# Moving ten adjacency blocks behind the mixing matrix in a graph-layer kernel

## Chip, core and metric

One core of a Trainium2 chip runs the whole kernel as one program. The metric is the device time of one execution in microseconds, lower is better. The kernel before takes 1739.46 us (median of three runs, 1737.73 to 1744.86).

## What is computed

The reference is one layer of a graph transformer on 1250 nodes of width 1024 with 20000 edges, followed by a mixture of experts:

```
xn = layernorm(x)
gnn = segment_sum(norm * (xn @ W.T + b)[col], row)     # edges and self loops
kv  = einsum("shd,she->hde", xn @ Wk.T, xn @ Wv.T)      # 16 heads of 64
mix = (einsum("shd,hde->she", xn @ Wq.T, kv) / 8) @ Wo.T
x1  = x + gnn + mix
out = x1 + experts(layernorm(x1))                       # top 4 of 8, and a shared one
```

The kernel uses that the linear attention has no softmax: `mix = xn @ M` with one 1024 x 1024 mixing matrix M made of W_q, kv and W_o. The edges become a dense matrix of adjacency counts, which is later multiplied with the features.

## The kernel before

All large products take float32 operands split in two parts, a high one (ACT converts) and a low one (DVE or POOL subtracts), and are computed as three matmuls each (`mm3`, lines 115 to 117). The program is a row of phases with a barrier between them. The first, `project_kv`, normalizes x, computes kv and sorts the edges into 79 pairs of chunks of 128 edges; by target node they fall into ten blocks of 128 nodes, and most blocks touch nine pairs. The change lies wholly in the second, `mixing_and_adjacency`. The third, `features_and_aggregate`, multiplies xn with W (here W_g), counts degrees and aggregates.

The second phase does two things that need nothing of each other:

- **The mixing matrix.** `products()` multiplies kv with W_o, eight slices j, two halves each. The slices of W_o go through a ring of three (`WB`): ACT converts (`wo_high`), DVE subtracts the even ones and POOL the odd ones, then ACT and DVE split the result into `matrix_hi` and `matrix_lo`. Then come eight strips, `m_rows(c)`: each is 48 matmuls of 128x512 for 128 rows of M, with a slice of W_q that SP loads (line 629) when the strip two before is done, ACT converts (line 702) and POOL subtracts (line 671). ACT copies each strip out, SP stores it (line 631).
- **The adjacency counts.** For block n, DVE makes a `self_row` (line 837), masks the edges of the block (lines 840 and 841), and then builds for each pair of chunks two one-hot rows of 640 sources (line 847), into a ring of eight pairs (`HOT`). Targets 640 apart share a row by a weight of 4096 (`FOLD`, `STEP`). PE's `adjacency(n)` reads the block's bounds into registers (lines 609 and 610), adds the self row (line 916), loops over the pairs with four matmuls of 256 or 384 columns each (line 923), and closes with two matmuls on zeros (line 927). ACT copies the sums out (`counts`, line 721), DVE takes the two counts apart (`decode`, lines 823 and 827), ACT writes the upper one (`counts_high`, line 728) and SP stores the block (line 623).

After the strips the buffers of W_q and W_o are free, and W_g of the next phase is loaded (line 644), converted by ACT in eight parts (line 129) and subtracted by POOL (line 679).

The order of all this is written out by hand, once for each engine. Before the change PE does blocks 0 and 1, the products, strips 0 and 1, then block and strip in turn for 2 to 5, block 6, strips 6 and 7, and blocks 7, 8 and 9. The orders of DVE, ACT and SP follow. Two dependences matter: PE's pair waits for its rows, DVE's rows wait for a free place in the ring,

```
dve.wait_ge(hot_used, done + 1)     # a place in the ring, line 845
pe.wait_ge(hot_ready, done + 1)     # the pair's rows, line 920
```

and each engine takes its instructions strictly in the order written.

Of the kernel before, what the change touches and what calls it, by code (L numbers as in the profile page):

```python
# [21 lines left out]
NT = N // T  # L22
C = D // P
# [101 lines left out]
def split(nc, act, dve, raw, hi, lo, raw_in, raw_value, hi_done, lo_done, n):  # L125

    if act is not None:
        act.wait_ge(raw_in, raw_value)
        nc.scalar.copy(hi, raw).then_inc(hi_done, 1)
    if dve is not None:  # L130
        dve.wait_ge(hi_done, n + 1)
        nc.vector.tensor_tensor(lo, raw, hi.bitcast(F32), ALU.subtract).then_inc(lo_done, 1)
# [413 lines left out]
def mixing_and_adjacency(nc, io, scr):  # L546

    with Phase(nc) as ctx:
# [64 lines left out]
        @block.sync  # L613
        def _(sp):
            for j in range(C):
                sp.dma_start(wo_raw[:, j, :], wo[j]).then_inc(o_in[j], 16)
            for b in range(2):
                sp.dma_start(by_block(m_buf, b), wq[:, :, b * P:(b + 1) * P]).then_inc(q_in[b], 16)

            def store_adjacency(n):  # L620
                sp.wait_ge(high_done, n + 1)
                sp.wait_ge(low_done, n + 1)
                sp.dma_start(scr["AT_hi"][:, :, n, :].rearrange("t p i -> p t i"),
                             hi[:, n % 2, :].bitcast(F32).rearrange("p (t i) -> p t i", i=T)).then_inc(at_out[n], 16)

            def rows_of(c):
                if c + 2 < C:
                    sp.wait_ge(m_mm, 2 * c + 2)
                    sp.dma_start(by_block(w_raw, c % 2), wq[:, :, (c + 2) * P:(c + 3) * P]).then_inc(q_in[c % 2], 16)
                sp.wait_ge(m_done, 2 * c + 2)  # L630
                sp.dma_start(scr["M"][c, :, :], m_buf[:, c % 2, :]).then_inc(m_out[c % 2], 16)

            store_adjacency(0)
            store_adjacency(1)
            rows_of(0)
            rows_of(1)
            for c in range(2, C - 2):
                store_adjacency(c)
                rows_of(c)
            store_adjacency(C - 2)  # L640
            rows_of(C - 2)
            sp.wait_ge(m_mm, 2 * C)
            for c in range(C):
                sp.dma_start(wg_raw[:, c, :], wg[c]).then_inc(g_in[c], 16)
            for b in range(2):
                load_tile(sp, scr["xT_hi_ring"][:, b, :].bitcast(F32), scr["xT_hi"], b, scr["x_first"][b])
                load_tile(sp, scr["xT_lo_ring"][:, b, :].bitcast(F32), scr["xT_lo"], b, scr["x_first"][b])
            rows_of(C - 1)
            for n in range(C - 1, NT):
                store_adjacency(n)  # L650
            for b in range(2):
                sp.wait_ge(m_out[b], 8 * C)
            wide = wide_counts(sp, scr)
            with sp.If(wide > 0):
                for n in range(NT):
                    sp.wait_ge(at_out[n], 16)
                for n in range(NT):
                    sp.wait_ge(w_high, n + 1)
                    sp.wait_ge(w_low, n + 1)
                    for name, t in (("AT_hi", hi[:, 0, :]), ("AT_lo", wide_lo[:, :])):  # L660
                        sp.dma_start(scr[name][:, :, n, :].rearrange("t p i -> p t i"), t.bitcast(F32).rearrange("p (t i) -> p t i", i=T)).then_inc(w_out, 16)
                    sp.wait_ge(w_out, 32 * n + 32)
# [19 lines left out]
        def _(act):  # L682
# [28 lines left out]
            def rows_of(c):  # L711
                m_copy(c)
                if c + 2 < C:
                    q_high(c + 2)

            def counts(n):
                act.wait_ge(acc_done, n + 1)
                if n >= 2:
                    act.wait_ge(low_done, n - 1)
                for k, (a, z) in enumerate(FOLDED):  # L720
                    i = nc.scalar.copy(whole[:, n % 2, a:z], acc[n % 2][k][:, 0:z - a])
                i.then_inc(whole_done, 1)

            def counts_high(n):
                act.wait_ge(upper_done, n + 1)
                if n >= 2:
                    act.wait_ge(at_out[n - 2], 16)
                nc.scalar.copy(hi[:, n % 2, FOLD:N], upper[:, :]).then_inc(high_done, 1)

            for j in range(WB):  # L730
                wo_high(j)
            counts(0)
            counts(1)
            counts_high(0)
            counts_high(1)
            for j in range(C):
                product_high(j)
                if j + WB < C:
# [2 lines left out]
                q_high(b, m_buf)  # L741
            rows_of(0)
            rows_of(1)
            for c in range(2, C - 2):
                counts(c)
                counts_high(c)
                rows_of(c)
            counts(C - 2)
            counts_high(C - 2)
            rows_of(C - 2)  # L750
            rows_of(C - 1)
            act.wait_ge(m_mm, 2 * C)
            for c in range(4):
                split(nc, act, None, wg_raw[:, c, :], scr["matrix_hi"][:, c, :], None, g_in[c], 16, g_hi_done, None, c)
            counts(C - 1)
            for c in range(4, C):
                split(nc, act, None, wg_raw[:, c, :], scr["matrix_hi"][:, c, :], None, g_in[c], 16, g_hi_done, None, c)
            counts_high(C - 1)
            counts(C)
            counts_high(C)  # L760
            counts(C + 1)
            counts_high(C + 1)
            wide = wide_counts(act, scr)
            with act.If(wide > 0):
                for n in range(NT):
# [13 lines left out]
        def _(dve):  # L779
# [49 lines left out]
            with dve.register("p2_dve_taken") as taken:  # L829
# [18 lines left out]
                        i.then_inc(hot_ready, 1)  # L848
                        dve.reg_add(taken, taken, 1)

                block_rows(0)
                for j in range(WB):
                    wo_low(j)
                block_rows(1)
                decode(0)
                decode(1)
                for j in range(C):
                    product_low(j)
                    wo_low(j + WB)
                for b in range(2):  # L860
                    low(m_buf[:, b, :], b, q_hi_done, b + 1, q_lo_done)
                for n in range(2, C - 1):
                    block_rows(n)
                    decode(n)
                block_rows(C - 1)
                block_rows(C)
                decode(C - 1)
                block_rows(C + 1)
                decode(C)
                decode(C + 1)  # L870

            wide = wide_counts(dve, scr)
            with dve.If(wide > 0):
# [6 lines left out]
                for n in range(NT):  # L880
                    link(nc.vector.tensor_scalar(wide_place[:, :], dst[:, :], -float(n * T), None, ALU.add))
                    with dve.Fori(0, NPAIR) as p:
                        for j in range(2):
                            c = dve.snap(2 * p + j)
# [17 lines left out]
        def _(pe):  # L902
# [3 lines left out]
            with pe.register("p2_pe_taken") as taken:  # L906
# [44 lines left out]
                            m = mm3(pe, pm[h][:, :], by_block(w_hi, c % 2)[:, j, :], by_block(w_lo, c % 2)[:, j, :], kvo_hi[:, j, half(h)], kvo_lo[:, j, half(h)], j == 0, j == C - 1)  # L951
                        m.then_inc(m_mm, 1)

                adjacency(0)
                adjacency(1)
                products()
                m_rows(0)
                m_rows(1)
                for c in range(2, C - 2):
                    adjacency(c)  # L960
                    m_rows(c)
                adjacency(C - 2)
                m_rows(C - 2)
                m_rows(C - 1)
                adjacency(C - 1)
                adjacency(C)
                adjacency(C + 1)

            wide = wide_counts(pe, scr)
            with pe.If(wide > 0):  # L970
# [1230 lines left out]
```

## Time and profile before

| | us |
|---|---|
| median of three runs | 1739.46 (1737.73 to 1744.86) |
| profiled execution | 1743.19, span 1741.40 |
| PE busy | 1601.4 (92%) |
| DVE busy | 734.6 (42%) |
| ACT busy | 453.9 (26%) |
| POOL busy | 268.1 (15%) |
| second phase, PE from block 0 to the end of block 9 | 233.06 to 453.14 |
| first matmul of the third phase | 463.55 |

The page divides the span into 40 slices; the second phase is the part from slice 6 to slice 11, where PE's busy share and its granted clock dip. Times in all rows count from the start of the profiled span. In a timeline each row is one instruction or a run of like ones: start, length, engine, line, operation, output and inputs, count, and in brackets the idle time before it with what ended it. "PEld" is PE's weight load, which comes ahead of each matmul.

### The profile page before, as it was taken

The numbers are of one execution on the slowest core, as the hardware profiler recorded it, in microseconds if no ns is written. First come the engines' busy times: TensorE is split into PE (matmuls) and PEld (weight loads), VectorE is DVE, ScalarE is ACT, GpSimd is POOL, SyncE is SP. The second block draws the span as 40 slices with busy tenths as digits, with TensorE's granted clock in tenths as the row PEclk, the third lists the DMA queues.
The fourth block names the chain that finished last, engine by engine and source line by source line (L and its number), as shares of the span: only waits on it lengthen the run. The fifth ranks groups of instructions, "written<-read, shape, count | busy, mean of one in ns | idle before, by whom it ended". The sixth has DMA issues, their size and how long they took to land. (4 is left out here: it accounts for less than half of the span.)

```text
span 1741.4 us, 23342 instructions
## 1 busy us (share of the span) xinstructions
PE 1601.4 (92%) x7648; PEld 1299.3 (75%) x7649; DVE 734.6 (42%) x1521; ACT 453.9 (26%) x868; POOL 268.1 (15%) x456
## 2 busy tenths in 40 slices
PE   6999948897699999999996999999999999999996
PEld 5878826664488787887774788888888888888884
DVE  8455865446333221654465324242333333242521
ACT  3331114122011200233334214241323232241411
POOL 3211102114000000000000122222121212222221
PEclk9999969998799999999998999999999999999998
DMA  7401131324243755523243426253444535253222
GB/s 286 177 25 40 34 121 59 99 79 184 74 158 133 277 184 168 190 97 110 97 153 114 169 60 191 64 165 99 110 134 104 160 86 174 60 173 80 51 52 60
DMA packets 77902, 211.05 MB, mean 121 GB/s; under 512 B 7032, under 2 KB 30328, under 8 KB 77840
## 3 DMA queue, kind: packets, MB, share of 16 engines
q1 hardware_dynamic: 63696, 160.88, 25.8%
q0 software_dynamic: 14144, 49.36, 12.6%
q8 instruction: 37, 0.61, 0.1%
q14 instruction: 25, 0.20, 0.0%
HBM read 152.76 MB, written 59.51 MB: 122 GB/s over the span
## 5 line engine op out<-in xcount | busy, mean ns | idle before, releaser
L2017 DVE TENSOR_TENSOR p_a<-p_sg,p_u 128x512 f32<-128x512 f32 x43 | 29.6, 687 | 342.5 <-PE p_u L117 342.5
L115 PE MATMUL p_y<-p_d_hi,p_aT_lo 128*128 128x512 f32 x364 | 147.3, 405 | 1.9 <-DVE p_aT_lo L2027 1.4
L115 PE MATMUL p_g<-p_gu_hi,p_xT_lo 128*128 128x512 f32 x344 | 140.5, 408 | 5.4 <-DVE p_gu_lo L2001 3.5
L117 PE MATMUL p_y<-p_d_hi,p_aT_hi 128*128 128x512 f32 x364 | 142.7, 392 | 0.0
L116 PE MATMUL p_y<-p_d_lo,p_aT_hi 128*128 128x512 f32 x364 | 142.3, 391 | 0.0
L117 PE MATMUL p_g<-p_gu_hi,p_xT_hi 128*128 128x512 f32 x344 | 135.2, 393 | 0.0
L116 PE MATMUL p_g<-p_gu_lo,p_xT_hi 128*128 128x512 f32 x344 | 134.7, 392 | 0.0
L117 PE MATMUL p_u<-p_gu_hi,p_xT_hi 128*128 128x512 f32 x344 | 134.0, 389 | 0.0
L115 PE MATMUL p_u<-p_gu_hi,p_xT_lo 128*128 128x512 f32 x344 | 133.9, 389 | 0.0
L116 PE MATMUL p_u<-p_gu_lo,p_xT_hi 128*128 128x512 f32 x344 | 133.9, 389 | 0.0
L79 POOL TENSOR_TENSOR spare<-spare 1x1 f32<-1x1 f32 x213 | 39.0, 183 | 560.9 <-DMA out_x<-p_y,p_to 218.7
L77 ACT COPY spare<-spare 1x1 f32<-1x1 f32 x116 | 21.9, 189 | 363.0 <-PE p_g L117 164.0
L1954 ACT CAST p_xT_hi<-p_xT 128x512 fp32r<-128x512 f32 x88 | 47.4, 588 | 238.5 <-PE p_xT L2059 238.5
L847 DVE TENSOR_SCALAR p_row<-p_nodes,p_src,p_masked 128x640 f16 x176 | 87.4, 543 | 45.5 <-PE p_acc L923 32.2
L923 PE MATMUL p_acc<-p_row,col 128*128 x352 | 69.4, 331 | 30.7 <-issue 15.6
L2023 DVE TENSOR_SCALAR p_y<-p_y,row_weights 128x512 f32<-128x512 f32 x43 | 32.2, 749 | 153.8 <-PE p_y L117 146.7
L923 PEld LDWEIGHTS p_acc<-p_row,col 128*128 x352 | 35.2, 100 | 65.2 <-issue 50.9
L115 PEld LDWEIGHTS p_g<-p_gu_hi,p_xT_lo 128*128 128x128 f32 x344 | 64.9, 189 | 23.1 <-DVE p_gu_lo L2001 6.1
L117 PEld LDWEIGHTS p_y<-p_d_hi,p_aT_hi 128*128 128x128 f32 x364 | 68.6, 188 | 15.1
L115 PEld LDWEIGHTS p_y<-p_d_hi,p_aT_lo 128*128 128x128 f32 x364 | 68.7, 189 | 14.8 <-DVE p_aT_lo L2027 1.6
L1924 POOL DMA_INDIRECT out_x<-p_y,p_to x43 | 75.1, 1748 | 25.8 <-issue 25.8
L116 PEld LDWEIGHTS p_y<-p_d_lo,p_aT_hi 128*128 128x128 f32 x364 | 68.9, 189 | 12.6
(350 smaller groups left out, 3497.5 us busy)
## 6 DMA issues: line engine op xcount, KB each, us to landing
gu_raw<-in_gate_up SPq DMA_DIRECT2D x64, 512.0 KB, 6.2
d_raw<-in_down SPq DMA_DIRECT2D x32, 512.0 KB, 6.6
p_x<-in_x SPq DMA_DIRECT2D x20, 512.0 KB, 5.1
xT_hi_ring<-xT_hi SPq DMA_DIRECT2D x20, 512.0 KB, 4.7
xT_lo_ring<-xT_lo SPq DMA_DIRECT2D x20, 512.0 KB, 5.6
AT_hi<-p_hi SPq DMA_DIRECT2D x10, 640.0 KB, 3.7
p_deg_at<-AT_hi SPq DMA_DIRECT2D x10, 640.0 KB, 4.0
p_at_hi<-AT_hi SPq DMA_DIRECT2D x10, 640.0 KB, 4.6
```

Source lines behind the costliest of these rows:

```text
L77: return self.nc.scalar.copy(at, zero)
L79: return self.nc.gpsimd.tensor_tensor(at, zero, zero, ALU.add)
L115: pe.matmul(out, lhs_lo, rhs_hi, start=start, stop=False)
L116: pe.matmul(out, lhs_hi, rhs_lo, start=False, stop=False)
L117: return pe.matmul(out, lhs_hi, rhs_hi, start=False, stop=stop)
L847: i = nc.vector.tensor_scalar(pick(row, at, j), nodes[:, :], src2[:, bass.ds(p, 1), j], masked2[:, bass.ds(p, 1), j], ALU.is_equal, ALU.mult)
L923: m = pe.matmul(a[k][:, 0:z - s], pick(col, p, j), pick(row, at, j)[:, s:z], start=False, stop=False)
L1924: pool.indirect_dma_start(out=out, out_offset=bass.IndirectOffsetOnAxis(ap=to_cell[:, 0:1].bitcast(U32), axis=0), in_=y[:, :], in_offset=N ...
L1954: nc.scalar.copy(xT_hi[:, h * HALF:(h + 1) * HALF], pxT[h][:, :]).then_inc(xT_hi_done, 1)
L2017: nc.vector.tensor_tensor(a[:, :], sg[:, :], pu[:, :], ALU.mult).then_inc(a_done, 1)
L2023: nc.vector.tensor_scalar(y[:, HALF:D], py[1][:, :], scr["row_weights"][:, bass.ds(slot, 1)], None, ALU.mult).then_inc(y_dve, 1)
```

## The change

The order is rewritten on PE, ACT, DVE and SP; no computation, buffer or size changes. PE now does the products, all eight strips, and then the ten blocks. DVE does its subtractions first and then builds rows, each block's counts being decoded behind the next block's rows. ACT does all strips, then for each block the counts, the upper counts and one part of the split of W_g. SP stores all counts at the end. POOL's order is the same; what it waits for comes at other times.

```diff
@@ -630,15 +630,8 @@
                 sp.wait_ge(m_done, 2 * c + 2)
                 sp.dma_start(scr["M"][c, :, :], m_buf[:, c % 2, :]).then_inc(m_out[c % 2], 16)
 
-            store_adjacency(0)
-            store_adjacency(1)
-            rows_of(0)
-            rows_of(1)
-            for c in range(2, C - 2):
-                store_adjacency(c)
+            for c in range(C - 1):
                 rows_of(c)
-            store_adjacency(C - 2)
-            rows_of(C - 2)
             sp.wait_ge(m_mm, 2 * C)
             for c in range(C):
                 sp.dma_start(wg_raw[:, c, :], wg[c]).then_inc(g_in[c], 16)
@@ -646,7 +639,7 @@
                 load_tile(sp, scr["xT_hi_ring"][:, b, :].bitcast(F32), scr["xT_hi"], b, scr["x_first"][b])
                 load_tile(sp, scr["xT_lo_ring"][:, b, :].bitcast(F32), scr["xT_lo"], b, scr["x_first"][b])
             rows_of(C - 1)
-            for n in range(C - 1, NT):
+            for n in range(NT):
                 store_adjacency(n)
             for b in range(2):
                 sp.wait_ge(m_out[b], 8 * C)
@@ -729,10 +722,6 @@
 
             for j in range(WB):
                 wo_high(j)
-            counts(0)
-            counts(1)
-            counts_high(0)
-            counts_high(1)
             for j in range(C):
                 product_high(j)
                 if j + WB < C:
@@ -741,25 +730,14 @@
                 q_high(b, m_buf)
             rows_of(0)
             rows_of(1)
-            for c in range(2, C - 2):
-                counts(c)
-                counts_high(c)
+            for c in range(2, C):
                 rows_of(c)
-            counts(C - 2)
-            counts_high(C - 2)
-            rows_of(C - 2)
-            rows_of(C - 1)
             act.wait_ge(m_mm, 2 * C)
-            for c in range(4):
-                split(nc, act, None, wg_raw[:, c, :], scr["matrix_hi"][:, c, :], None, g_in[c], 16, g_hi_done, None, c)
-            counts(C - 1)
-            for c in range(4, C):
-                split(nc, act, None, wg_raw[:, c, :], scr["matrix_hi"][:, c, :], None, g_in[c], 16, g_hi_done, None, c)
-            counts_high(C - 1)
-            counts(C)
-            counts_high(C)
-            counts(C + 1)
-            counts_high(C + 1)
+            for n in range(NT):
+                counts(n)
+                counts_high(n)
+                if n < C:
+                    split(nc, act, None, wg_raw[:, n, :], scr["matrix_hi"][:, n, :], None, g_in[n], 16, g_hi_done, None, n)
             wide = wide_counts(act, scr)
             with act.If(wide > 0):
                 for n in range(NT):
@@ -848,26 +826,18 @@
                         i.then_inc(hot_ready, 1)
                         dve.reg_add(taken, taken, 1)
 
-                block_rows(0)
                 for j in range(WB):
                     wo_low(j)
-                block_rows(1)
-                decode(0)
-                decode(1)
                 for j in range(C):
                     product_low(j)
                     wo_low(j + WB)
                 for b in range(2):
                     low(m_buf[:, b, :], b, q_hi_done, b + 1, q_lo_done)
-                for n in range(2, C - 1):
+                block_rows(0)
+                for n in range(1, NT):
                     block_rows(n)
-                    decode(n)
-                block_rows(C - 1)
-                block_rows(C)
-                decode(C - 1)
-                block_rows(C + 1)
-                decode(C)
-                decode(C + 1)
+                    decode(n - 1)
+                decode(NT - 1)
 
             wide = wide_counts(dve, scr)
             with dve.If(wide > 0):
@@ -951,20 +921,11 @@
                             m = mm3(pe, pm[h][:, :], by_block(w_hi, c % 2)[:, j, :], by_block(w_lo, c % 2)[:, j, :], kvo_hi[:, j, half(h)], kvo_lo[:, j, half(h)], j == 0, j == C - 1)
                         m.then_inc(m_mm, 1)
 
-                adjacency(0)
-                adjacency(1)
                 products()
-                m_rows(0)
-                m_rows(1)
-                for c in range(2, C - 2):
-                    adjacency(c)
+                for c in range(C):
                     m_rows(c)
-                adjacency(C - 2)
-                m_rows(C - 2)
-                m_rows(C - 1)
-                adjacency(C - 1)
-                adjacency(C)
-                adjacency(C + 1)
+                for n in range(NT):
+                    adjacency(n)
 
             wide = wide_counts(pe, scr)
             with pe.If(wide > 0):
```

In the rows of the built programs below, ISA stands for register and semaphore instructions, `x2` for two alike in a row.

PE at the end of an adjacency block, before: block 2, with the last matmuls of its loop, and what follows.

```order
L923 MATMUL p_acc<-p_row,col 128x384
L925 ISA
L917 COMPARE_AND_BRANCH
L927 MATMUL p_acc<-zero 128x2 x2
L115 MATMUL p_m<-matrix_hi,p_w_lo 128x512
L116 MATMUL p_m<-matrix_lo,p_w_hi 128x512
L117 MATMUL p_m<-matrix_hi,p_w_hi 128x512
```

The same place after the change, at the end of block 0 (lines are some 30 lower).

```order
L893 MATMUL p_acc<-p_row,col 128x384
L895 ISA
L887 COMPARE_AND_BRANCH
L897 MATMUL p_acc<-zero 128x2 x2
L609 TENSOR_LOAD bounds
L609 ISA x2
L610 TENSOR_LOAD bounds
L610 ISA x2
L886 MATMUL p_acc<-p_self_row,p_eye 128x256
```

Where a strip's 48 matmuls followed, the next block's bounds and self row follow.

ACT at the end of the phase, before: the last copies of strips, the split of W_g in two groups of four, and the counts of blocks 7 to 9.

```order
L709 COPY p_m<-p_m 128x512 x4
L129 CAST matrix_hi<-matrix_raw 128x1024 x4
L721 CAST p_whole<-p_acc 128x256
L721 CAST p_whole<-p_acc 128x384
L129 CAST matrix_hi<-matrix_raw 128x1024 x4
L728 CAST p_hi<-p_upper 128x640
```

After the change, the last copies of strips and the first two blocks.

```order
L702 COPY p_m<-p_m 128x512 x4
L714 CAST p_whole<-p_acc 128x256
L714 CAST p_whole<-p_acc 128x384
L721 CAST p_hi<-p_upper 128x640
L129 CAST matrix_hi<-matrix_raw 128x1024
L714 CAST p_whole<-p_acc 128x256
L714 CAST p_whole<-p_acc 128x384
```

The split of W_g, and with it POOL's eight subtractions, is taken apart into single parts, each behind a block's upper counts.

## Rows read from the trace of the kernel before

**Rows 1.** Table of stretches: length, busy us by engine, granted PE clock, DMA, GB/s.
```profile
233.06:259.03 25.97, 16.72 (x76) 7.42 (x77) 19.90 (x43) 2.33 (x4) 2.34 (x1) 0.79 0.39 137
259.03:278.51 19.48, 12.78 (x50) 8.44 (x49) 15.70 (x22) 16.91 (x27) 7.17 (x3) 1.00 0.23 68
278.51:411.06 132.55, 123.66 (x584) 91.28 (x585) 55.89 (x135) 22.48 (x36) 14.12 (x6) 0.99 0.24 77
411.06:420.60 9.54, 7.32 (x45) 4.09 (x44) 6.65 (x9) 4.77 (x5) 4.32 (x2) 1.00 0.87 336
420.60:442.70 22.10, 9.95 (x40) 4.16 (x40) 21.04 (x24) 5.26 (x7) 14.73 (x7) 0.61 0.47 181
442.70:453.14 10.44, 8.12 (x33) 3.32 (x32) 6.44 (x16) 1.48 (x3) 0.00 (x0) 0.67 0.29 87
```

**Rows 2.** PE's weight loads, block 1: start, length, group, idle before and its releaser.
```profile
246.10 0.11 PEld L927 LDWEIGHTS p_acc<-zero 128*128 128x128 bf16 x2 [0.16 <-issue]
...
248.05 0.67 PEld L923 LDWEIGHTS p_acc<-p_row,col 128*128 x4 [0.51 <-issue]
...
258.89 0.11 PEld L927 LDWEIGHTS p_acc<-zero 128*128 128x128 bf16 x2 [0.17 <-issue]
```

**Rows 3.** The same view, block 2 behind strip 1.
```profile
302.60 2.16 PEld L923 LDWEIGHTS p_acc<-p_row,col 128*128 x16
...
305.03 0.53 PEld L923 LDWEIGHTS p_acc<-p_row,col 128*128 x4 [0.26 <-issue]
...
310.54 0.11 PEld L927 LDWEIGHTS p_acc<-zero 128*128 128x128 bf16 x2 [0.16 <-issue]
```

**Rows 4.** SP's timeline: loads of W_q slices 2, 3 and 7.
```profile
291.47 0.38 SPq L629 DMA_DIRECT2D p_w_raw<-in_wq  x1
...
302.67 0.37 SPq L629 DMA_DIRECT2D p_w_raw<-in_wq  x1
...
380.57 0.37 SPq L629 DMA_DIRECT2D p_w_raw<-in_wq  x1
```

**Rows 5.** PE's weight loads, end of block 8 and block 9.
```profile
442.51 0.11 PEld L927 LDWEIGHTS p_acc<-zero 128*128 128x128 bf16 x2 [0.16 <-issue]
...
444.97 0.53 PEld L923 LDWEIGHTS p_acc<-p_row,col 128*128 x4 [0.36 <-issue]
...
452.93 0.11 PEld L927 LDWEIGHTS p_acc<-zero 128*128 128x128 bf16 x2 [0.16 <-issue]
```

**Rows 6.** POOL's timeline: two subtractions for W_o, then the eight for W_g.
```profile
233.68 2.34 POOL L671 TENSOR_TENSOR p_w_lo<-matrix_raw,p_w_hi 128x1024 fp32r<-128x1024 f32 x1 [5.70 <-ACT p_w_hi L129]
...
263.85 2.38 POOL L671 TENSOR_TENSOR p_w_lo<-matrix_raw,p_w_hi 128x1024 fp32r<-128x1024 f32 x1 [27.83 <-ACT p_w_hi L129]
...
416.28 19.05 POOL L679 TENSOR_TENSOR matrix_lo<-matrix_raw,matrix_hi 128x1024 fp32r<-128x1024 f32 x8 [27.88 <-ACT matrix_hi L129]
```

**Rows 7.** DVE's timeline: row builds, one decode, two kinds of subtraction for W_o.
```profile
243.20 2.35 DVE L812 TENSOR_TENSOR p_w_lo<-matrix_raw,p_w_hi 128x1024 fp32r<-128x1024 f32 x2
...
246.97 8.18 DVE L847 TENSOR_SCALAR p_row<-p_nodes,p_src,p_masked 128x640 f16 x18 [0.52 <-DVE p_masked L841]
...
265.72 1.59 DVE L812 TENSOR_TENSOR p_w_lo<-matrix_raw,p_w_hi 128x1024 fp32r<-128x1024 f32 x1
...
311.56 0.49 DVE L823 TENSOR_SCALAR p_upper<-p_whole 128x640 int32<-128x640 int32 x1 [6.98 <-ACT p_whole L721]
...
314.88 7.24 DVE L847 TENSOR_SCALAR p_row<-p_nodes,p_src,p_masked 128x640 f16 x16 [0.52 <-DVE p_masked L841]
...
416.50 22.57 DVE L847 TENSOR_SCALAR p_row<-p_nodes,p_src,p_masked 128x640 f16 x18 [0.52 <-DVE p_masked L841]
```

**Rows 8.** The page's costliest groups: all row builds of the ten blocks.
```profile
L847 DVE TENSOR_SCALAR p_row<-p_nodes,p_src,p_masked 128x640 f16 x176 | 87.4, 543 | 45.5 <-PE p_acc L923 32.2
```

**Rows 9.** ACT's timeline: high counts of block 1, and slice 3 of W_q.
```profile
261.13 0.73 ACT L728 CAST p_hi<-p_upper 128x640 fp32r<-128x640 int32 x1 [0.62 <-DVE p_upper L823]
...
307.04 1.04 ACT L702 CAST p_w_hi<-p_w_raw 128x1024 fp32r<-128x1024 f32 x1 [3.79 <-DMA p_w_raw<-in_wq]
```

## Prediction, written before the changed kernel was run

> **What bounds the kernel now.** I read the page's busy shares first, then a table of the stage cut at its turning points, then the timelines of the engines inside it. The table of stretches [rows 1] is the map. PE owns the end of this stage nearly everywhere: while strips and blocks 2 to 6 alternate it is busy 123.66 of 132.55 us. The two stretches in which blocks stand alone are different: 16.72 of 25.97 us for blocks 0 and 1, and 9.95 of 22.10 us for block 8. So a block's length is not its matmul time, and the question is what a block costs in each surrounding.
>
> Three kinds of block are in the trace.
> - *Alone, behind another block* [rows 2]: block 1. From the closing weight load of block 0 to that of block 1 pass 12.79 us: 1.95 us until the first pair of chunks is loaded, then 10.84 us for nine pairs, 1.2 us each.
> - *Behind a strip* [rows 3]: the first four pairs take 2.43 us together (0.6 each), and the other five 5.51 (1.1 each). The strip was still computing when PE's instruction stream had come to the block, so bounds, loop entry and four pairs were waiting ready behind it. SP's loads of the next strip [rows 4] give the cost: two strips with no block between are 11.20 us apart, strip and block 19.475 (four periods in 77.90 us), so a block behind a strip costs 8.28 us.
> - *Alone, with little of its rows ready* [rows 5]: block 9 has 2.46 us before the first pair and 7.96 for seven pairs. The granted clock there was 0.67 of 2.4 GHz on the mean [rows 1], and the pace per pair is the same as at full clock. So it is not the matmul rate that sets the pace; what is left is the loop, eleven instructions of which four are matmuls.
>
> Block 8 is a fourth kind, a hole: 22.10 us [rows 1]. POOL makes eight subtractions for W_g back to back, 19.05 us [rows 6], and DVE's 18 row builds take 22.57 us in its shadow, where 18 take 8.18 us elsewhere [rows 7]. PE waits for rows.
>
> **The change, part by part.** It removes and adds no instruction of weight; it moves all ten blocks behind strip 7.
>
> *Leaves.* Blocks 0 and 1 at the front, 25.97 us [rows 1]; blocks 2 to 6 between strips, 5 x 8.28 = 41.4 us [rows 4]; blocks 7, 8 and 9 at the end, 9.54 + 22.10 + 10.44 = 42.08 us [rows 1]. Together 109.45 us.
>
> *Arrives.* Only block 0 still follows a strip. It has eight pairs (176 row builds [rows 8] are 88 pairs; by the DVE timeline nine in each of blocks 1 to 6 and 8, ten in 7, seven in 9): 8.28 - 1.2 = 7.1 us. Blocks 1 to 6 and 8 stand alone. Between 12.79 us measured [rows 2] and block 9 with two pairs added but the shorter entry (1.95 + 7.96 + 2.4 = 12.31) [rows 2, 5] I take 12.6: 7 x 12.6 = 88.2. Block 7 with one pair more: 13.8. Block 9 as measured: 10.4. Together 119.5 us, so **+10 us** against what leaves. Put another way: five blocks lose the 4.3 us a strip gave each, blocks 0, 1 and 9 stay as they are, and closing the hole of block 8 gives back 9.5.
>
> *The front.* The products with W_o, which came at 259.03, start as soon as the first parts of W_o are split. The second is taken up at 233.68 by POOL [rows 6], and its 2.34 us were covered by block 0, which began at 233.06 [rows 1]. They are bare now, and the first products do not have the full clock yet (granted 0.79 on the mean in this stretch, 1.00 in the next) [rows 1]. Against that, ACT's conversion of block 1's counts at 261.13 no longer stands ahead of the first copies of products [rows 9]. Worst case is the whole 2.34 us, best case -1. I take **+1**.
>
> *Strips alone.* A strip needs its W_q slice loaded, split by ACT and subtracted by POOL while the one before computes. Slice 3 is asked for at 302.67, ACT takes it at 307.04 for 1.04 us [rows 9], POOL needs 2.4 [rows 6]: ready 7.9 us after the request. The cover is now one strip, 11.2 us [rows 4], so 3.3 us remain and I cost it at nothing. If the load came later than that, each microsecond would be paid up to six times.
>
> *POOL's W_g subtractions.* They no longer come in one burst: ACT now splits one part after each block's counts, so eight of the ten blocks carry one of 2.4 us. DVE is near PE's pace then. Its cycle is 3.32 us from the decode at 311.56 to the first row at 314.88 [rows 7] and 8.18 us for nine pairs, 11.5 against PE's 12.6. A subtraction starts about 0.5 + 0.7 + 1.0 = 2.3 us behind the decode (shift on DVE, ACT's two copies), which is right ahead of the rows. If only the rows wait for it, DVE loses some 1.5 us a block (13.0); if it also holds up the masking op ahead of them, 2.3 us (13.8). Over 12.6 that is 0.4 to 1.2 us a block, against a lead of 3 to 5 us that the ring of eight pairs gives at the start. Following it through the ten blocks, PE loses nothing in the first case, and some 5.5 us from block 6 on in the second. I take **+2**. SP's stores of counts and the loads of W_g and xT move with it, and end long before the last block, as does ACT.
>
> Sum: 10 + 1 + 2 = **+13 us**. The profiled execution took 1743.19 us, 3.7 above the median 1739.46; it would become 1756, and against the median I predict **1752.5 us**.
>
> **A rule beside the row.** Which of POOL's cases holds is not shown for rows alone: one DVE subtraction with two SBUF operands, begun at 265.72 while POOL ran from 263.85 to 266.23, took 1.59 us where such a one takes 1.18 (2.35 for two) [rows 6, 7]. So ops with two SBUF inputs wait too, and the masking op is one. The Trainium skill, SBUF — State Buffer, section Who interferes with whom, states it as a rule: VectorE instructions in a two-port performance mode, or with two SBUF inputs, contend with GpSimd for one port pair, and who begins first keeps it for its whole instruction. By that rule the sum would be 11 + 5.5; the trace agrees as far as this one op goes.
>
> **Rivals.**
> 1. *DVE becomes the bound.* Every subtraction stops masking and rows alike, PE waits from block 6 on: 11 + 5.5 = +16.5, and +20 if entries are as long as block 9's. For it: the rows stretched to 22.57 us. Against: the ring's lead, and single subtractions instead of a burst. It is also what the rule of the Trainium skill named above would bring. 1756 to 1760; chance 0.14.
> 2. *The block's entry disappears.* Ten blocks in a row are one long instruction stream; if PE's stream reaches the next block's bounds while the last pairs compute, the 1.95 us entry of nine blocks shrinks to the 0.3 it has behind a strip: 9 x 1.6 = -15, sum -2, no change, about 1738. Against: from block 0 to block 1 it did not [rows 2], although rows were being built ahead. It decides as soon as entries are under 1 us. Chance 0.11.
> 3. *Faster: pairs come at 0.6 us.* If it is ready rows, not the strip's cover, that let four pairs go at 0.6 us, nine blocks save 4 x 0.6 each, 21.6 us: -9, about 1731. It decides if PE starts a block with four or more pairs built and needs no strip. Against: in block 1 DVE was ahead of PE (8.18 us of building against 10.84) and the pace stayed 1.2 [rows 2, 7]. Chance 0.05.
>
> **How the numbers follow.** The forecast as it stands has 0.70. Its own edges: solo blocks at 12.3 (-2), no DVE loss (-2), front -1 (-2) give +7; with the runs' own spread below the median, 1744. At the top, rival 1 with its long entries, 1760, and 1 for the front: 1761. Rivals 2 and 3 stay outside. About 0.5% (8.7 us) is what a measurement of this kernel can tell from no change. Slower: the forecast but for its lower edge, 0.65, and rival 1's 0.14: 0.79. Within: that edge 0.05 and rival 2: 0.16. Faster: 0.05.
>
> **What would show it.** Right: eight strips 11.2 us apart with no gap; strip 0 some 25 us earlier, at about 253.5; one block of about 7 us, then closing weight loads 12 to 13 us apart; the stage's last block ending about 466 instead of 453. DVE's rows show one stretched op or a late masking op in blocks 2 to 9 and PE waits for rows, if at all, late. Wrong: entries under 1 us, pairs under 1 us apart deep inside the run of blocks, strips farther apart than 11.5 us, or a change of more than 3 us outside this stage.

## The result, and the profile after

The changed kernel takes **1753.02 us** (median of five runs, 1751.8 to 1756.27); the kernel before took 1739.46. The ratio is 1.0076, 95% interval [1.0056, 1.0096]: slower by 13.6 us, where 13 us were predicted. The profiled execution of the changed kernel took 1752.72 us, its span is 1751.0.

Two lines of its page: the busy times, and the row builds that answer to [rows 8] (line 847 is now line 825).

```profile
PE 1610.4 (92%) x7648; PEld 1302.4 (74%) x7649; DVE 734.4 (42%) x1521; ACT 454.0 (26%) x868; POOL 268.3 (15%) x456
...
L825 DVE TENSOR_SCALAR p_row<-p_nodes,p_src,p_masked 128x640 f16 x176 | 70.6, 444 | 97.8 <-PE p_acc L893 83.8
```

The same 176 row builds take 444 ns each instead of 543, so 17 us of stretched rows are gone. DVE's total is unchanged all the same (734.4 against 734.6): something else on DVE has become longer by about as much.

The table of stretches of the new order, columns as in [rows 1]: the strips, block 0, block 1 and block 6.

```profile
252.32:343.42 91.10, 91.10 (x385) 73.06 (x385) 9.39 (x23) 15.11 (x21) 14.42 (x6) 0.98 0.23 75
343.42:350.42 7.00, 5.53 (x35) 3.21 (x35) 4.97 (x13) 0.59 (x1) 0.00 (x0) 1.00 0.80 295
350.42:362.45 12.03, 7.27 (x41) 3.66 (x40) 9.15 (x18) 2.43 (x4) 2.37 (x1) 1.00 1.01 395
...
411.29:426.76 15.47, 9.94 (x41) 4.05 (x41) 13.02 (x26) 3.08 (x5) 3.58 (x2) 0.67 0.20 64
```

The strips are dense, 91.10 of 91.10 us. Block 0, still behind a strip, takes 7.00 us, block 1 alone 12.03. Block 6 takes 15.47: here the order pays for something more.

SP's timeline: the first loads of the phase, then the loads of W_q, of which the first and the last of six are shown.

```profile
225.97 4.04 SPq L616 DMA_DIRECT2D matrix_raw<-in_woT  x8
...
265.21 0.37 SPq L629 DMA_DIRECT2D p_w_raw<-in_wq  x1
...
321.21 0.37 SPq L629 DMA_DIRECT2D p_w_raw<-in_wq  x1
```

Five periods in 56.00 us are 11.20 us each, as two strips with no block between had in [rows 4]: the strips lose nothing by standing alone. In this execution the phase begins at 225.97 and strip 0 at 252.32, 26.35 us later. Before it began at 227.20 and strip 0 at 278.51 [rows 1], 51.31 us later. Strip 0 is 24.96 us earlier, counted from the phase's start.

PE's weight loads through the ten blocks. A row on `zero` closes a block, a row on `p_row` behind one on `p_self_row` is the next block's first pair.

```profile
343.54 2.16 PEld L893 LDWEIGHTS p_acc<-p_row,col 128*128 x16
...
350.42 0.11 PEld L897 LDWEIGHTS p_acc<-zero 128*128 128x128 bf16 x2 [0.15 <-issue]
351.74 0.11 PEld L886 LDWEIGHTS p_acc<-p_self_row,p_eye 128*128 128x128 bf16 x2 [1.21 <-issue]
352.25 0.54 PEld L893 LDWEIGHTS p_acc<-p_row,col 128*128 x4 [0.39 <-issue]
...
362.45 0.11 PEld L897 LDWEIGHTS p_acc<-zero 128*128 128x128 bf16 x2 [0.16 <-issue]
...
364.38 0.56 PEld L893 LDWEIGHTS p_acc<-p_row,col 128*128 x4 [0.36 <-issue]
...
398.91 0.11 PEld L897 LDWEIGHTS p_acc<-zero 128*128 128x128 bf16 x2 [0.16 <-issue]
...
401.06 0.54 PEld L893 LDWEIGHTS p_acc<-p_row,col 128*128 x4 [0.58 <-issue]
...
411.29 0.11 PEld L897 LDWEIGHTS p_acc<-zero 128*128 128x128 bf16 x2 [0.15 <-issue]
...
416.30 0.42 PEld L893 LDWEIGHTS p_acc<-p_row,col 128*128 x3 [3.24 <-issue]
...
426.76 0.11 PEld L897 LDWEIGHTS p_acc<-zero 128*128 128x128 bf16 x2 [0.20 <-issue]
...
441.19 0.11 PEld L897 LDWEIGHTS p_acc<-zero 128*128 128x128 bf16 x2 [0.15 <-issue]
...
454.33 0.11 PEld L897 LDWEIGHTS p_acc<-zero 128*128 128x128 bf16 x2 [0.15 <-issue]
...
465.34 0.11 PEld L897 LDWEIGHTS p_acc<-zero 128*128 128x128 bf16 x2 [0.15 <-issue]
```

Block 0 has the four quick pairs that a block behind a strip has [rows 3] (16 weight loads in 2.16 us), every later block has the long entry (350.42 to 352.25, 362.45 to 364.38) and no quick pairs. Blocks 1 to 4 close 12.0 to 12.2 us apart (48.49 us for four), block 5 12.38, and from block 6 on 15.47, 14.43 (ten pairs), 13.14 and 11.01 (seven pairs).

Why block 6: DVE's timeline, then POOL's, in the same stretch.

```profile
344.74 7.24 DVE L825 TENSOR_SCALAR p_row<-p_nodes,p_src,p_masked 128x640 f16 x16 [80.44 <-PE p_acc L893]
...
356.18 0.32 DVE L818 SCALAR_TENSOR_TENSOR p_masked<-e_dst,p_weight 128x158 f32<-128x158 f32 x1
356.53 2.35 DVE L819 SCALAR_TENSOR_TENSOR p_masked<-e_dst,p_masked 128x158 f32<-128x158 f32 x1
359.38 8.15 DVE L825 TENSOR_SCALAR p_row<-p_nodes,p_src,p_masked 128x640 f16 x18 [0.51 <-PE p_acc L893]
...
386.19 8.15 DVE L825 TENSOR_SCALAR p_row<-p_nodes,p_src,p_masked 128x640 f16 x18 [0.51 <-DVE p_masked L819]
...
399.98 0.80 DVE L825 TENSOR_SCALAR p_row<-p_nodes,p_src,p_masked 128x640 f16 x2 [0.90 <-DVE p_masked L819]
...
402.34 0.80 DVE L825 TENSOR_SCALAR p_row<-p_nodes,p_src,p_masked 128x640 f16 x2 [0.34 <-issue]
...
409.13 0.80 DVE L825 TENSOR_SCALAR p_row<-p_nodes,p_src,p_masked 128x640 f16 x2 [0.33 <-PE p_acc L893]
...
412.34 2.35 DVE L819 SCALAR_TENSOR_TENSOR p_masked<-e_dst,p_masked 128x158 f32<-128x158 f32 x1
415.21 8.17 DVE L825 TENSOR_SCALAR p_row<-p_nodes,p_src,p_masked 128x640 f16 x18 [0.52 <-DVE p_masked L819]
```

```profile
356.32 2.37 POOL L672 TENSOR_TENSOR matrix_lo<-matrix_raw,matrix_hi 128x1024 fp32r<-128x1024 f32 x1 [27.21 <-ACT matrix_hi L129]
...
412.12 2.39 POOL L672 TENSOR_TENSOR matrix_lo<-matrix_raw,matrix_hi 128x1024 fp32r<-128x1024 f32 x1 [13.23 <-ACT matrix_hi L129]
```

The second masking op (line 819) takes 2.35 us where its neighbour of the same size takes 0.32, and each time it begins inside one of POOL's eight subtractions: here 0.21 us behind POOL's start, at 356.53, and it ends at 358.88, 0.19 us behind POOL's end at 358.69. So DVE's cycle is 13.40 us (359.38 to 386.19 is two), against PE's 12.15. DVE's first rows are 5.0 us ahead of PE's first pair in block 2 (359.38 against 364.38), 1.1 us in block 5 (399.98 against 401.06), and in block 6 PE's loads stand idle for 3.24 us before the first pair. From there on PE goes at DVE's pace: its first pairs of blocks 6 and 7 are 13.41 us apart (416.30 and 429.71).

The last step into block 6 is larger than the others, and not by POOL alone. In block 5 DVE's pairs of rows come 1.13 us apart instead of 0.91, so that its 18 rows take 9.95 us (399.98 to 409.93) instead of 8.15, and from the rows of block 5 to those of block 6 pass 15.23 us instead of 13.40. By this count some 1.8 us of what PE waits for in block 6 are these slow rows.

### The profile page after: what moved, and what is told of

It reads as the page before. It is cut to its first block and busy times, and to the rows that moved or that the text cites. A ratio compares the mean times of both kernels' runs of the same rounds, so it can differ in the third digit from the quotient of the medians.

```text
span 1751.0 us, 23342 instructions
## 1 busy us (share of the span) xinstructions
PE 1610.4 (92%) x7648; PEld 1302.4 (74%) x7649; DVE 734.4 (42%) x1521; ACT 454.0 (26%) x868; POOL 268.3 (15%) x456
## 3 DMA queue, kind: packets, MB, share of 16 engines
q0 software_dynamic: 14144, 49.36, 12.6%
## 5 line engine op out<-in xcount | busy, mean ns | idle before, releaser
L825 DVE TENSOR_SCALAR p_row<-p_nodes,p_src,p_masked 128x640 f16 x176 | 70.6, 444 | 97.8 <-PE p_acc L893 83.8
L893 PE MATMUL p_acc<-p_row,col 128*128 x352 | 76.9, 348 | 26.4 <-issue 14.2
L116 PEld LDWEIGHTS p_y<-p_d_lo,p_aT_hi 128*128 128x128 f32 x364 | 68.6, 189 | 12.6
```

The lines of the kernel that those rows point to most:

```text
L116: pe.matmul(out, lhs_hi, rhs_lo, start=False, stop=False)
L825: i = nc.vector.tensor_scalar(pick(row, at, j), nodes[:, :], src2[:, bass.ds(p, 1), j], masked2[:, bass.ds(p, 1), j], ALU.is_equal, ALU.mult)
L893: m = pe.matmul(a[k][:, 0:z - s], pick(col, p, j), pick(row, at, j)[:, s:z], start=False, stop=False)
```

## The experiments

Ratios below are to executions of the kernel before that were taken together with each of these runs (their medians are 1741.8 and 1741.43 us), and differences in us follow the ratios.

The theory after reading this: the order itself costs what a strip no longer gives to five blocks, less the hole of block 8; and POOL's subtractions, which had made that hole, now cost PE some 7 us by way of the masking op. The rival: PE's loop or entry is longer late in the run of blocks for reasons of its own, and POOL's subtractions beside the masking op are only a coincidence.

**The changed kernel without POOL's subtractions of W_g.** ScalarE writes zeros to `matrix_lo` instead, in the place where it splits the part, so the low part of W_g is missing from the result.

```diff
-            for c in range(C):
-                pool.wait_ge(g_hi_done, c + 1)
-                nc.gpsimd.tensor_tensor(scr["matrix_lo"][:, c, :], wg_raw[:, c, :], ...
...
+                    act.wait_ge(g_hi_done, n + 1)
+                    nc.scalar.mul(scr["matrix_lo"][:, n, :], scr["matrix_hi"][:, n, :].bitcast(F32), 0.0).then_inc(g_lo_done, 1)
```

> The order after the change, with POOL's eight subtractions for W_g left out: ACT writes zeros there instead (1 us each, on an engine that waits most of this stage), so the low part of W_g is missing from the result. Theory: the changed kernel pays for two things, PE's own pace in blocks that stand alone, and the wait of DVE's second masking op for each subtraction (2.35 instead of 0.32 us), which makes DVE the slower engine from block 5 on. From the closing loads, blocks 2 to 5 take about 12.1 us, so blocks 1 to 9 would take 7 x 12.1 + 13.3 + 9.7 = 107.9 instead of 114.9: 7 us less, 1746. Rival: PE's late waits come from something else, rows that are slow in themselves or the start-up of each block; then nothing changes, 1753.

Measured: 1746.61 us, ratio to the kernel before 1.0035 [1.0024, 1.0046]. Against the changed kernel's 1.0076 that is 0.41%, 7.1 us, with some 4 us either way by the two intervals. The masking op by tile: in the changed kernel, then without the subtractions (the columns are minimum, median and maximum in ns, first and last start).

```profile
L819 DVE SCALAR_TENSOR_TENSOR p_masked<-e_dst,p_masked x8: 2346/2347/2351, 356.5 to 453.5; 128x158 f32<-128x158 f32 x8
```

```profile
L818 DVE SCALAR_TENSOR_TENSOR p_masked<-e_dst,p_masked x8: 324/324/324, 356.7 to 442.8; 128x158 f32<-128x158 f32 x8
```

And PE's closing weight loads of this run, blocks 4 to 8:

```profile
398.72 0.11 PEld L896 LDWEIGHTS p_acc<-zero 128*128 128x128 bf16 x2 [0.16 <-issue]
...
410.91 0.11 PEld L896 LDWEIGHTS p_acc<-zero 128*128 128x128 bf16 x2 [0.20 <-issue]
...
423.32 0.11 PEld L896 LDWEIGHTS p_acc<-zero 128*128 128x128 bf16 x2 [0.15 <-issue]
...
436.65 0.11 PEld L896 LDWEIGHTS p_acc<-zero 128*128 128x128 bf16 x2 [0.15 <-issue]
...
448.78 0.11 PEld L896 LDWEIGHTS p_acc<-zero 128*128 128x128 bf16 x2 [0.15 <-issue]
```

Blocks 5 to 8 take 12.19, 12.41, 13.33 and 12.13 us, where the changed kernel has 12.38, 15.47, 14.43 and 13.14. Blocks 1 to 9 take 108.45 us instead of 114.92. The theory holds; PE's loop has no late slowness of its own. The slow rows of block 5 are in this run too (394.02 to 403.98), but DVE is 6.6 us ahead of PE there (394.02 against 400.64), and they cost nothing. So of the 6.5 us that separate the two traces some 1.8, by estimate, are time that the slow rows take in both runs and that PE feels only where the subtractions have used up DVE's lead.

**The kernel before without them**, the same edit at ACT's two places.

> The order before, with the same eight subtractions left out (zeros from ACT, low part of W_g missing). Theory: block 8 was 22.1 us long only because POOL's burst held up DVE's rows; without it 12.1, so 10 us less than before: 1729.5, and the two orders without subtractions lie 16.5 apart, the price of PE's pace alone. Rival: block 8's rows were slow because of the loads of W_g and xT that land at that time; then no change, 1739.5.

Measured: 1732.52 us, ratio 0.9941 [0.9927, 0.9955], 10.3 us less than the kernel before. PE's closing weight loads of blocks 7 and 8:

```profile
422.42 0.11 PEld L928 LDWEIGHTS p_acc<-zero 128*128 128x128 bf16 x2 [0.16 <-issue]
...
434.69 0.11 PEld L928 LDWEIGHTS p_acc<-zero 128*128 128x128 bf16 x2 [0.16 <-issue]
```

Block 8 closes 12.27 us behind block 7, where it took 22.10 [rows 1]. So the hole was POOL's burst, and not the loads of W_g and xT, which still land there. Without subtractions the two orders are 1.0035 - 0.9941 = 0.94% apart, 16.4 us, with some 3 us either way. That is the price of the order alone. The changed kernel's 0.76% can be split into this 0.94%, plus the 0.41% that its subtractions cost, less the 0.59% that they cost before; the split adds up by construction and is no check.

The two profiled executions are a check of a rougher kind. From the phase's first load to the first matmul of the features they take 243.43 and 230.40 us, only 13.0 apart. But in this execution of the old order block 0's masking op, too, began behind a subtraction of POOL (for W_o, 231.45 behind 231.11) and took 2.35 us, and strip 0 began 53.84 us behind the first load instead of 51.31. By parts the order alone comes to 16.8: 6.97 us for block 0 and 108.45 for blocks 1 to 9 arrive in the run without subtractions, 99.62 leave (109.45 with 12.27 for block 8 in place of 22.10), and the front adds 1. In the trace of the kernel before, block 0's masking op ended 0.09 us ahead of that subtraction (233.59 against 233.68) and took 0.32.

**A block behind every strip.** The opposite of the change: blocks 0 and 1 go from the front to behind strips 0 and 1, and only 8 and 9 stand alone.

```diff
-                adjacency(0)
-                adjacency(1)
                 products()
-                m_rows(0)
-                m_rows(1)
-                for c in range(2, C - 2):
-                    adjacency(c)
+                for c in range(C):
                     m_rows(c)
...
+                    adjacency(c)
```

> The order before with one difference: blocks 0 and 1 do not stand at the front but behind strips 0 and 1, so that blocks 0 to 7 each follow the strip of their number, and blocks 8 and 9 end the stage as before. Theory: a block behind a strip costs 8.3 us whatever its number, because PE's instruction stream runs ahead under the strip; the front loses 25.97 us, blocks 0 and 1 come back at 7.1 and 8.3, the bare start of the products costs 1: 9.6 us less than before, 1730. Rival: blocks 0 and 1 cover the loading and splitting of W_o, and a block costs the same 12 to 13 us anywhere once its rows must be built: no change within 3 us, 1737 to 1742.

Measured: 1730.38 us, ratio 0.9934 [0.9921, 0.9948], 11.5 us less. PE's weight loads of block 0 behind strip 0, and then of block 7's end and block 8's:

```profile
264.61 2.16 PEld L904 LDWEIGHTS p_acc<-p_row,col 128*128 x16
...
271.46 0.11 PEld L908 LDWEIGHTS p_acc<-zero 128*128 128x128 bf16 x2 [0.15 <-issue]
...
409.14 0.11 PEld L908 LDWEIGHTS p_acc<-zero 128*128 128x128 bf16 x2 [0.16 <-issue]
411.07 0.53 PEld L904 LDWEIGHTS p_acc<-p_row,col 128*128 x4 [0.39 <-issue]
414.62 0.67 PEld L904 LDWEIGHTS p_acc<-p_row,col 128*128 x4 [3.02 <-issue]
...
430.88 0.11 PEld L908 LDWEIGHTS p_acc<-zero 128*128 128x128 bf16 x2 [0.16 <-issue]
```

Block 0 gets its four quick pairs as soon as it stands behind a strip (264.61, 2.16 us for four), and closes 6.85 us later; alone at the front it took 13.04 us from 233.06 to 246.10 [rows 1, 2], of which 3.8 lie ahead of its first pair at 236.87, since DVE had only begun with its rows. Block 1 is the cleaner case: 7.91 us behind strip 1 (283.00 to 290.91), 12.79 alone [rows 2]. The theory holds, with 11.5 us won where 9.6 were expected, and what a strip gives a block is confirmed from the other side. The hole of block 8 is still there, 21.74 us.

**The subtractions at another moment.** In the changed kernel ACT splits its part of W_g directly behind the block's first counts, ahead of the upper counts, so that POOL begins some 4 us earlier and meets DVE's rows instead of the masking op.

```diff
                 counts(n)
-                counts_high(n)
                 if n < C:
                     split(nc, act, None, wg_raw[:, n, :], ...
+                counts_high(n)
```

> The order after the change, but ACT converts a part of W_g directly after a block's counts, before the upper counts, so POOL's subtraction starts about 2 us after PE closes a block, while DVE builds rows, and not ahead of the masking op. Theory: rows wait for POOL as the masking op does, as the rows of block 8 in the kernel before did; DVE loses about 2 us a block all the same: 1751 to 1754. Rival: single subtractions only hurt the masking op, on which the whole block waits, and rows have slack in the ring: about 7 us less, 1746.

Measured: 1747.21 us, ratio 1.0032 [1.002, 1.0045], as fast as without any subtraction. DVE's timeline of block 2 and POOL's:

```profile
357.87 0.32 DVE L819 SCALAR_TENSOR_TENSOR p_masked<-e_dst,p_masked 128x158 f32<-128x158 f32 x1
358.70 9.77 DVE L825 TENSOR_SCALAR p_row<-p_nodes,p_src,p_masked 128x640 f16 x18 [0.51 <-DVE p_masked L819]
```

```profile
364.73 2.49 POOL L672 TENSOR_TENSOR matrix_lo<-matrix_raw,matrix_hi 128x1024 fp32r<-128x1024 f32 x1 [9.79 <-ACT matrix_hi L129]
```

The theory stated for this run falls in what it made of the time, and its rival has it right (1746). The rows do lose some to POOL, 9.77 us for 18 instead of 8.15, as it said; but the masking op is at 0.32 again, and PE hardly waits. From the view of waits, by who waited for whom (total us, times, longest), the changed kernel and this one (without any subtraction it is 8.3, 19, 0.5, so it is the longest that tells):

```profile
PE p_acc L893 <- DVE p_row L825: 11.2, 20, 2.7
```

```profile
PE p_acc L893 <- DVE p_row L825: 7.5, 17, 0.5
```

DVE's rows of block 2 begin 6.1 us ahead of PE's first pair here (358.70 against 364.83), where the changed kernel has 5.0; its cycle is 13.0 at first (358.70 to 371.69) and 12.4 in block 6 (411.28 to 423.69), where the changed kernel has 13.40 and 13.42, and 15.23 in block 5; its lead sinks to 3.0 us in block 6 (411.28 against 414.24) and stays there. So rows that are held for 1.0 to 1.7 us a block let the lead last, and a masking op held for 2.0 did not: half a microsecond to one a block, and one at the start, decided over 7 us.

**A block behind every strip, without the subtractions.**

> The order with each strip's block behind it, and GpSimd's eight subtractions of W_g left out (ScalarE writes zeros in their place, so the low part of W_g is missing from the products). Theory: the kernel with a block behind each strip still has a hole of 9.9 us in block 8 (PE idle 2.80, 3.54 and 3.54 us, each until a pair of DVE's rows), made by GpSimd's subtractions alone; without them block 8 takes 12.1 us between the closing weight loads instead of 21.7 and the ratio to the kernel before falls from 0.9934 by 9.6/1740 to 0.988 (some 1718 to 1719 us against 1739.5). Rival: block 8 is also held up by DVE's lead alone (its rows could not begin until block 7's places came free), and less than half of the hole goes: ratio above 0.990.

Measured: 1718.32 us, ratio 0.9868 [0.9853, 0.9883], 0.0066 or 11.5 us below the kernel with a block behind every strip. PE's closing weight loads of blocks 7 and 8:

```profile
408.11 0.11 PEld L909 LDWEIGHTS p_acc<-zero 128*128 128x128 bf16 x2 [0.15 <-issue]
...
420.27 0.11 PEld L909 LDWEIGHTS p_acc<-zero 128*128 128x128 bf16 x2 [0.15 <-issue]
```

Block 8 closes 12.16 us behind block 7. The theory holds; the 2 us by which the gain is above the hole are within the two intervals.

**A block behind every strip, subtractions on DVE.** Nothing is left out here: DVE makes all eight between the decoding of block 8 and that of block 9.

```diff
+                def g_low(c):
+                    dve.wait_ge(g_hi_done, c + 1)
+                    nc.vector.tensor_tensor(scr["matrix_lo"][:, c, :], wg_raw[:, c, :], ...
...
                 decode(C)
+                for c in range(C):
+                    g_low(c)
                 decode(C + 1)
```

> The order with each strip's block behind it, and the eight subtractions of W_g on DVE, ahead of the last block's decoding, instead of on GpSimd; nothing is left out. Theory: the hole of block 8 closes as it does without the subtractions (9.6 us), and the subtractions (estimate 1.2 us each by DVE's own subtractions of W_o, 9.6 us for eight) fall into time that DVE has left behind its last rows, of which some 4 to 8 us is free before the last block's end; what sticks out is 1 to 5 us: ratio 0.989 to 0.991. Rival: DVE becomes late for the last block's decoding with all 9.6 us, so nothing is won over GpSimd doing them: ratio 0.993 to 0.994, as the kernel with a block behind each strip measured.

Measured: **1720.80 us, ratio 0.9885 [0.987, 0.99]**, 1.15% or 20 us faster than the kernel before; by the ratios the changed kernel is 33 us slower than it (1.0076 - 0.9885 of 1739). DVE's timeline at the end of the phase:

```profile
405.11 8.17 DVE L829 TENSOR_SCALAR p_row<-p_nodes,p_src,p_masked 128x640 f16 x18 [0.51 <-DVE p_masked L823]
...
423.99 9.17 DVE L835 TENSOR_TENSOR matrix_lo<-matrix_raw,matrix_hi 128x1024 fp32r<-128x1024 f32 x8
433.07 0.49 DVE L805 TENSOR_SCALAR p_upper<-p_whole 128x640 int32<-128x640 int32 x1
```

Block 8's rows take 8.17 us instead of 22.57 [rows 7]. The eight subtractions take 9.17 us on DVE, 1.15 each, against 19.05 on POOL [rows 6]. ACT has the last counts ready at 431.10 + 0.75 = 431.85 in this run, and the last decoding begins at 433.07: only 1.2 of the 9.17 us stick out, as the theory had it (1 to 5).

**The changed kernel, subtractions on DVE**, one behind each decoding from block 1's on.

> The changed kernel, with the eight subtractions of W_g on DVE (one behind each block's decoding from the second on) instead of on GpSimd; nothing is left out. Theory: DVE's cycle is then some 11.4 + 1.2 = 12.6 us a block against 13.4 in the changed kernel and PE's 12.1, so its lead of 5 us over PE lasts through the eight blocks (8 x 0.5 = 4 us): ratio to the kernel before 1.0035 to 1.005, as with the subtractions left out (1.0035) or on GpSimd at a harmless moment (1.0032). Rival: what costs is any time that DVE loses per block, whoever subtracts; DVE falls behind by half of what it fell behind before and the ratio is 1.006 or above.

Measured: 1747.66 us, ratio 1.0034 [1.0022, 1.0045]. The ratio comes out just under the 1.0035 to 1.005 of the theory, and the rival falls, but DVE's cycle is not the 12.6 us that the theory had: a cycle in which it waits for nothing takes 11.94 us here (370.82 to 382.76 between the starts of rows), under PE's 12.15, and in the next it stands 0.64 us for a place in the ring. A subtraction of 1.22 us makes the cycle only 0.54 longer than the 11.40 of the run without them (407.23 to 418.63 there), since part of it falls where DVE stood idle ahead of the self row (0.47 us in each block there). The lead stays as long as the ring allows. Three different ways of keeping POOL off the masking op (no subtraction, an earlier one, DVE) come out at 1.0035, 1.0032 and 1.0034.

## Why the prediction was right, step by step

*The blocks that leave, 109.45 us, and the strips alone at no cost.* Right: 91.10 us of strips without a gap, W_q slices 11.20 us apart.

*The front, +1.* Right: strip 0 was to come 25.97 - 1 = 25 us earlier and came 24.96 earlier. The first products ran at the lower of the two clock levels, 1.2 GHz, as said: 0.63 us a matmul until 238.15, with a granted clock of 0.50 from 226.00 on, and 0.39 a little later, with 0.98 from there to 242.00; that was within the 1 us. That it fits to 0.04 us is luck: in the other trace of the old order strip 0 came 2.5 us later.

*Block 0 behind a strip, 7.1.* Measured 7.00.

*Solo blocks at 12.6 (13.8 for block 7, 10.4 for block 9).* This term was mis-sized by 0.5 us a block: unhindered ones take 12.03 to 12.16. The number came from block 1 of the kernel before, 12.79 us, which I read as entry plus "nine pairs, 1.2 us each". Its first pairs were 1.2 us apart, but the later ones 1.27, which the sum over nine hides; why they were is open. In the run without subtractions blocks 1 to 9 take 108.45 us where the prediction had 112.4.

*POOL's subtractions, +2 between 0 and 5.5.* Mis-sized the other way: they cost 6.5 us by the traces (114.92 against 108.45) and 7.1 by the ratios. The step that failed is the choice between the two cases. The second one, in which the masking op is held up, was described with its place (from block 6 on), and it is what happened, eight times out of eight; a value nearer to the first was taken. It also came out above its own bound of 5.5, but not by a greater loss per block: 13.40 against PE's 12.15 is 1.25 us a block, where 13.8 against 12.6 had been 1.2. What it had not in it are the slow rows of block 5, 1.8 us, which come when the lead is used up.

*The rule beside the row.* It had been said that by the rule of the Trainium skill, SBUF — State Buffer, section Who interferes with whom, the case with the masking op would hold. The trace agrees: an op with two inputs from SBUF that begins 0.2 us behind POOL's subtraction ends 0.2 us behind it, and one that begins 0.14 us ahead (line 818 at 356.18 against POOL at 356.32) takes its usual 0.32. Had I trusted the one stretched subtraction [rows 7] and the rule together, the term would have been 5.5.

*The sum.* Measured by parts: 7.00 + 114.92 = 121.92 us arrive, 109.45 leave, the front adds 1.0: +13.5, and the medians differ by 13.6. Predicted were +13. Two errors, -4 for the solo blocks and +4.5 for POOL, cancelled; the total owes its closeness to that, which is luck, and its sign and the size of the main term, +10 for the order, to the readings of the blocks. The second way in which the prediction adds up the order, five blocks at 4.3 less 9.5, gives 12.1 and not 10: it leaves out that block 0 at the front had cost more than an ordinary solo block. Of the signs that it named, the closing loads 12 to 13 us apart hold for blocks 1 to 5 only. Outside the phase the two profiled executions differ by 3.9 us the other way (spans 1751.0 and 1741.40; the phase, from its first load to the first matmul of the features, 249.86 and 236.35). The one of the kernel before was 3.7 us above its median, so this can't be told from the spread of the runs.

*The rivals.* Rival 1 (DVE becomes the bound) is in its mechanism what happened, from block 6, with a time smaller than its 1756, because the solo blocks were cheaper; of masking and rows only the masking was held. Rival 2 fell: the entry is 1.83 and 1.93 us in blocks 1 and 2, as long as it was. Rival 3 fell: no pair behind the first block comes under 1.1 us. What the prediction held against it was weak, since in block 1 of the kernel before never more than three pairs stood built ahead. Block 1 of the changed kernel is the test: eight pairs were built (344.74 + 7.24 = 351.98) before its first was loaded at 352.25, and they still went 1.2 us apart. What gives four quick pairs is the strip in front, as the kernel with a block behind every strip shows once more; that PE's instruction stream runs ahead under the strip is the reading that fits, but no run shows the stream itself.

## What to carry to other kernels

In this kernel a stretch of short loops costs less where a dense stretch of the same engine stands in front of it (a block takes 7.9 us behind a strip and 12.1 behind another block); gathering such stretches in one place gives that cover up for all but one. When a helper engine's instruction holds up an engine that runs ahead into a ring, what it costs is its loss per cycle against the pace of the engine behind, times the cycles, less the lead: below that it is free, and moving the hold, shortening it by half a microsecond or giving the work to the delayed engine itself can be worth all of it. And a stage's pace is to be read from single iterations, not from a whole with its entry and end.

## What the runs showed that was not expected

- The masking op with two inputs from SBUF took 2.35 us instead of 0.32 beside POOL, in each of eight cases, and once more in the old order without the subtractions of W_g; the row builds beside POOL lost 1.6 us of one subtraction's 2.49. In a burst of eight subtractions 18 rows take 22.16 to 22.57 us, so they lose 14.0 to 14.4 of POOL's 19 us.
- With one subtraction a block, 18 rows lost 1.0 us in some blocks and 1.6 in others (9.18 and 9.77 us); what decides between them stays open.
- The eight subtractions take 9.17 us on DVE and 19.05 on POOL; on POOL they had cost the kernel before 10 us and the changed one 7.
- In block 5 of the changed kernel DVE's pairs of rows came 1.13 us apart (402.34, 403.47 and so on) instead of 0.91, with 0.33 us before each that the profile puts down to issue. The run without subtractions shows the same in the same block, so it is not POOL; with the subtractions on DVE block 5 has 8.17 us for its 18 rows and no such gaps. Its cause stays open.
- Pairs 1.2 us apart do not change with the clock: in block 9 of the run without subtractions the granted clock is 0.53 on the mean from 450.70 to 453.10 and 1.00 from 455.50 on, weight loads of a pair take 0.67 us at first and 0.53 later, and the pairs start 1.20 us apart throughout. At the lower level PE is busy for 2.32 of those 2.40 us, so the matmuls just fit.
